# Expert layer: gates split into high and low parts before their transpose, experts spread in twos on row halves of the array

**Trace summary.** One profiled execution on the slowest core, in us unless ns is written; L12 is line 12 of the kernel. 1 busy time (PEld: TensorE's weight loads), 2 busy tenths in 40 slices (PEclk: granted clock), 3 DMA queues, 4 the chain that ended last, 5 costly groups with the idle time before them and its releaser, 6 DMA issues.

```text
span 1271.5 us, 32080 instructions
## 1 busy us (share of the span) xinstructions
PE 1152.8 (91%) x10554; PEld 941.7 (74%) x10554; DVE 986.7 (78%) x2499; ACT 771.9 (61%) x2314; POOL 568.4 (45%) x729
## 2 busy tenths in 40 slices
PE   3888886789898869999999999999999997999997
PEld 3555554688888747777777777777777766999997
DVE  6688885588888777778788778787877876788885
ACT  2445553222222249888989888899888894344342
POOL 2777775444444554444545445445444342011112
PEclk9999998799999989999999999999999998999999
DMA  8000000000000000000000000000000000000000
GB/s 282 10 2 0 0 1 2 1 2 1 0 1 0 1 1 2 1 2 1 2 2 1 0 0 0 0 0 0 0 0 0 2 1 1 6 13 12 8 12 19
DMA packets 14303, 12.32 MB, mean 10 GB/s; under 512 B 1778, under 2 KB 12564, under 8 KB 13972
## 3 DMA queue, kind: packets, MB, share of 16 engines
q1 hardware_dynamic: 14228, 11.34, 2.9%
HBM read 9.24 MB, written 2.10 MB: 9 GB/s over the span
## 4 chain that ended last, share of the span: by engine, by line
PE 56%; DVE 14%; issue 8%; POOL 4%; ACT 1%; DVEq 1%; POOLq 0%; ACTq 0%
PE bank L191 14%; PE bank L976 10%; PE bank L1041 10%; PE bank L1070 10%; PE bank L1083 5%; PE bank L840 4%; POOL rstd L365 2%; DVE stat L298 2%; DVE hT L1230 1%; DVE gg L1222 1%; PE bank L795 1%; DVE yn L314 1%; POOL X L370 1%; DVE mv L303 1%; DVE fh_hi L1191 1%
## 5 line engine op out<-in xcount | busy, mean ns | idle before, releaser
L993 ACT ACTIVATE work<-bank,work 128x256 f32<-128x256 f32 x512 | 236.0, 474 | 60.0 <-DVE work L985 59.2
L985 DVE TENSOR_REDUCE work<-bank 128x2 f32<-128x512 f32 x256 | 164.0, 682 | 113.2 <-PE bank L976 113.2
L1007 POOL TENSOR_TENSOR work<-work 128x512 f32<-128x512 f32 x64 | 66.7, 1041 | 279.0 <-DVE work L1001 279.0
L959 POOL TENSOR_TENSOR work<-work 128x512 f32<-128x512 f32 x128 | 164.3, 1284 | 30.2 <-DVE work L951 15.8
L1013 ACT ACTIVATE work<-work 128x256 f32<-128x256 f32 x384 | 161.7, 509 | 0.0
L1041 PE MATMUL bank<-ident,work 128*128 128x128 f32 x1024 | 141.9, 279 | 5.1 <-DVE work L949 1.6
L1041 PEld LDWEIGHTS bank<-ident,work 128*128 128x128 f32 x1024 | 111.7, 141 | 38.5 <-issue 19.9
L1070 PE MATMUL bank<-work 128*64 128x256 f32 x1024 | 138.5, 392 | 0.5 <-DVE work L1056 0.5
L840 PE MATMUL bank<-WrT,moe_work 128*128 128x128 f32 x1024 | 137.4, 278 | 0.7 <-POOL moe_work L817 0.7
L363 POOL TENSOR_SCALAR ve<-mv 128x2 f32<-128x2 f32 x128 | 28.6, 223 | 240.1 <-DVE mv L303 240.1
L976 PE MATMUL bank<-work 32*128 32x256 f32 x2048 | 130.4, 391 | 2.6 <-ACT work L993 1.6
(11 more groups left out here) (176 smaller groups left out, 2903.9 us busy)
## 6 DMA issues: line engine op xcount, KB each, us to landing
X<-in_x SPq DMA_DIRECT2D x4, 512.0 KB, 5.9
wF<-in_L_ffn_h_w SPq DMA_DIRECT2D x2, 1024.0 KB, 9.7
out<-X SPq DMA_DIRECT2D x16, 128.0 KB, 1.8
w_qkv<-in_L_attn_w_qkv SPq DMA_DIRECT2D x1, 1536.0 KB, 9.2
WrT<-in_L_ffn_Wr SPq DMA_DIRECT2D x1, 1024.0 KB, 5.1
w_out<-in_L_attn_w_out SPq DMA_DIRECT2D x1, 512.0 KB, 10.5
wF<-in_L_ffn_w_w SPq DMA_DIRECT2D x2, 256.0 KB, 8.5
rope_sin<-in_rope_sin SPq DMA_DIRECT2D x1, 256.0 KB, 3.2
```

Source lines behind the costliest of these rows:

```text
L959: nc.gpsimd.tensor_tensor((QT if kind == "q" else KT)[:, p, a, :], rc[:, ru % 2, :], rs_[:, ru % 2, :], ALU.add).then_inc(c_rope, 1)
L985: nc.vector.tensor_reduce(nmax[:, QUAD * a + j, :], SB_[j][:, :].rearrange("p (t k) -> p t k", t=T), AX.X, ALU.max, negate=True).then_inc( ...
L993: ins = nc.scalar.activation(pr[:, a % 2, j, t, :], SB_[j][:, t * LEN:(t + 1) * LEN], ACT.Exp, bias=nmax[:, h, t:t + 1], accum_out=psum_[: ...
```

**Timings so far.**

| | us |
|---|---|
| device time, median of 3 | 1272.51 |
| profiled execution, its own time | 1273.35 |
| its span | 1271.5 |
| PE busy over the span | 1152.8 (91%) |
| DVE busy over the span | 986.7 (78%) |
| 320 to 360 us: PE / DVE / ACT / POOL busy of 40 us | 35.77 / 33.43 / 9.28 / 20.15 |
| 360 to 400 us: PE / DVE / ACT / POOL busy of 40 us | 35.89 / 33.98 / 9.28 / 18.62 |

**Reference program.**

```python
def _L0_ffn_ref(u, centroids, expert_biases, Wr, br, Ws, bs):
    s = softmax(einsum('bsd,ed->bse', u, centroids) + expert_biases)
    topk_vals, topk_idx = top_k(s, 2)
    g_topk = sum(one_hot(topk_idx, 16) * topk_vals[..., None], axis=-2)
    xe = einsum('bsd,eod->bseo', u, Wr) + br
    routed = einsum('bse,bseo->bso', g_topk, xe)
    shared = (einsum('bsd,eod->bso', u, Ws) + sum(bs, axis=0)) / 2
    return u + routed + shared
# x is [16, 256, 128]; x = x + layernorm(_L0_ffn_ref(layernorm(x), ...))
```

**Patch.** The gates are summed over the two choices into gf, rounded into ghi, and laid down as ghi and gf - ghi in adjoining columns, twice (in both halves of 64 columns), before the transpose; gT then holds both parts after ScalarE's copy. The subtraction on VectorE behind that copy, its place in MOE_ORDER and its semaphore b_lo are gone; what waited for it waits for ScalarE's copy (b_gs). A spread now serves two pairs: the matmuls alternate between rows 0 to 63 and rows 64 to 127 of gT and of the selector, each with 64 rows, and write to two banks. TensorE issues these after pairs 1, 3, 5 and 7 in place of one after every pair. The experts that make up a pair are renumbered by pair_expert.

```diff
--- before.py
+++ after.py
@@ -79,6 +79,7 @@
         ysb = sb("ysb", [P, T, E])
         la_qkv = sb("la_qkv", [P, 3 * E])
         la_out = sb("la_out", [P, E])
+        ghi = sb("ghi", [P, T, EXPERTS], F32R)
         centT = sb("centT", [P, EXPERTS])
         ix8 = sb("ix8", [P, T, 8], U32)
         ebias = sb("ebias", [P, EXPERTS])
@@ -678,6 +679,7 @@
         g2 = carve(T, 2)
         oh = carve(T, 2, EXPERTS)
         gp = carve(2, T, P)
+        gf = carve(T, EXPERTS)
         xg = carve(4, 2 * LEN)
         gs = carve(2 * LEN)
         XPAIRS = EXPERTS // 2
@@ -714,7 +716,7 @@
                 ins = nc.tensor.transpose(RB[:, 256 + t * P:256 + (t + 1) * P], gp[:, p, t, :], ident[:, :])
             ins.then_inc(b_gt, 1)
 
-        MOE_ROUTER_MARKS, MOE_ROUTER_PARTS = 10, 8
+        MOE_ROUTER_MARKS, MOE_ROUTER_PARTS = 12, 10
         MOE_EXP_PART = 4
 
         def moe_router_vector(dve, ch, i, p, part):
@@ -753,13 +755,20 @@
                 ch.need()
                 ch.mark(nc.vector.tensor_tensor(
                     oh, oh, g2.rearrange("p t (k e) -> p t k e", e=1).to_broadcast([P, T, 2, EXPERTS]), ALU.mult))
+            elif part == 7:
+                ch.need()
+                ch.mark(nc.vector.tensor_tensor(gf, oh[:, :, 0, :], oh[:, :, 1, :], ALU.add))
+            elif part == 8:
+                ch.need()
+                ch.mark(nc.vector.tensor_copy(ghi[:, :, :], gf))
             else:
                 ch.need()
                 dve.wait_ge(b_gt, reached(i - 1))
-                one, two = (oh[:, :, k, :].rearrange("p t (o e) -> p t o e", o=1).to_broadcast([P, T, 2, EXPERTS])
-                            for k in range(2))
-                nc.vector.tensor_tensor(gp[:, p, :, 0:64].rearrange("p t (o e) -> p t o e", o=2)[:, :, :, 0:EXPERTS],
-                                        one, two, ALU.add).then_inc(b_g, 1)
+                full, high = (a.rearrange("p t (o e) -> p t o e", o=1).to_broadcast([P, T, 2, EXPERTS])
+                              for a in (gf, ghi[:, :, :]))
+                halves = gp[:, p, :, :].rearrange("p t (o e) -> p t o e", o=2)
+                nc.vector.tensor_copy(halves[:, :, :, 0:EXPERTS], high)
+                nc.vector.tensor_tensor(halves[:, :, :, EXPERTS:2 * EXPERTS], full, high, ALU.subtract).then_inc(b_g, 1)
 
         def moe_router_scalar(act, i, p):
             act.wait_ge(b_nm, i + 1)
@@ -777,24 +786,26 @@
             act.wait_ge(b_sh, reached(i - 1))
             nc.scalar.activation(gT[:, p, :], RB[:, 256:256 + LEN], ACT.Copy).then_inc(b_gs, 1)
 
-        def moe_low_vector(dve, i, p):
-
-            dve.wait_ge(b_gs, i + 1)
-            nc.vector.tensor_tensor(gT[32:64, p, :], RB[32:64, 256:256 + LEN], gT[32:64, p, :], ALU.subtract)\
-                .then_inc(b_lo, 1)
-
-        def moe_spread_tensor(pe, i, p, k):
-
-            if k == 0:
-                pe.wait_ge(b_lo, i + 1)
-            if k % 4 == FAR:
-                pe.wait_ge(b_ge, reached(far_done(i, k) - 1))
-            else:
-                pe.wait_ge(b_xg, reached(pairs_done(i, k) - 3))
+        def pair_expert(k, e):
+
+            return 4 * (k // 2) + 2 * e + k % 2
+
+        def moe_spread_tensor(pe, i, p, m):
+
+            if m == 0:
+                pe.wait_ge(b_gs, i + 1)
+            for k in (2 * m, 2 * m + 1):
+                if k % 4 == FAR:
+                    pe.wait_ge(b_ge, reached(far_done(i, k) - 1))
+                else:
+                    pe.wait_ge(b_xg, reached(pairs_done(i, k) - 3))
             for e in range(2):
-                ins = nc.tensor.matmul(XB[k % 4][:, e * LEN:(e + 1) * LEN], sel[:, 2 * k + e, :], gT[:, p, :],
-                                       start=True, stop=True)
-            ins.then_inc(b_gk, 1)
+                for k in (2 * m, 2 * m + 1):
+                    rows = slice(64 * (k % 2), 64 * (k % 2) + 64)
+                    ins = nc.tensor.matmul(XB[k % 4][:, e * LEN:(e + 1) * LEN], sel[rows, pair_expert(k, e), :],
+                                           gT[rows, p, :], start=True, stop=True)
+                    if e == 1:
+                        ins.then_inc(b_gk, 1)
 
         def moe_scaled_vector(dve, i, k):
 
@@ -837,13 +848,13 @@
             for e in range(2):
                 for t in range(T):
                     x_ = xg[:, k % 4, e * LEN + t * P:e * LEN + (t + 1) * P]
-                    ins = nc.tensor.matmul(moe_y(p)[:, t, :], x_, WrT[:, (2 * k + e) * E:(2 * k + e + 1) * E],
+                    ins = nc.tensor.matmul(moe_y(p)[:, t, :], x_, WrT[:, pair_expert(k, e) * E:(pair_expert(k, e) + 1) * E],
                                            start=False, stop=(k == XPAIRS - 1 and e == 1 and t == T - 1))
             ins.then_inc(b_main, 1)
 
 
-        MOE_ORDER = (("norm", 0), ("norm", 1), ("pair", 4), ("late", 4), ("late", 5), ("late", 6), ("late", 7), ("pair", 5),
-                     ("norm", 2), ("pair", 6), ("norm", 3), ("norm", 4), ("low", 0), ("norm", 5), ("next", 0),
+        MOE_ORDER = (("norm", 0), ("norm", 1), ("pair", 4), ("late", 4), ("late", 5), ("late", 6), ("late", 7), ("late", 8), ("late", 9), ("pair", 5),
+                     ("norm", 2), ("pair", 6), ("norm", 3), ("norm", 4), ("norm", 5), ("next", 0),
                      ("early", 0), ("norm", 6), ("norm", 7), ("early", 1), ("next", 1), ("early", 2), ("norm", 8),
                      ("early", 3), ("next", 2))
 
@@ -1283,8 +1294,8 @@
             sp.dma_start(la_qkv[:, :], w["L0_attn_W_qkv"]).then_inc(s_w[LA], 16)
             sp.dma_start(la_out[:, :], w["L0_attn_W_out"]).then_inc(s_w[LA], 16)
             sp.wait_ge(s_brz, 1)
-            for dst, src in ((br[0:EXPERTS, :], w["L0_ffn_br"]), (br[32:32 + EXPERTS, :], w["L0_ffn_br"]),
-                             (br[64:66, :], w["L0_ffn_bs"])):
+            for dst, src in ((br[0:EXPERTS, :], w["L0_ffn_br"]), (br[EXPERTS:2 * EXPERTS, :], w["L0_ffn_br"]),
+                             (br[32:34, :], w["L0_ffn_bs"])):
                 sp.dma_start(dst, src).then_inc(s_br, 16)
             for dst, src in ((centT[:, :], w["L0_ffn_centroids"]), (WrT[:, :], w["L0_ffn_Wr"]),
                              (WsT[:, :, :], w["L0_ffn_Ws"]),
@@ -1336,7 +1347,7 @@
                 if i_is(i, 2):
                     nc.gpsimd.memset(gp.rearrange("p a t e -> p (a t e)"), 0.0).then_inc(s_gp, 1)
                     pool.wait_ge(s_gp, 1)
-                    nc.gpsimd.memset(gp[:, :, :, 64:66], 0.5).then_inc(s_gp, 1)
+                    nc.gpsimd.memset(gp[:, :, :, 32:34], 0.5).then_inc(s_gp, 1)
                     pool.wait_ge(s_const, 16 * 7)
                     nc.gpsimd.tensor_copy(sel[:, :, :], own[:, :].rearrange("p (e o) -> p e o", o=1)
                                           .to_broadcast([P, EXPERTS, P])).then_inc(s_sel, 1)
@@ -1502,7 +1513,6 @@
             for k in range(len(n1)):
                 run_piece(1, n1, k, SEQS - 1, 1)
 
-            moe_low_vector(dve, 0, 0)
             for k in range(FAR):
                 moe_scaled_vector(dve, 0, k)
             rch.begin(1)
@@ -1524,8 +1534,6 @@
                         moe_router_vector(dve, rch, i + 1, 1 - p, part)
                     if what == "pair":
                         moe_scaled_vector(dve, i, part)
-                    if what == "low" and not i_is(i, SEQS - 1):
-                        moe_low_vector(dve, i + 1, 1 - p)
                     if what == "next" and not i_is(i, SEQS - 1):
                         moe_scaled_vector(dve, i + 1, part)
             over_sequences(dve, moe_step)
@@ -1788,8 +1796,8 @@
             pe.wait_ge(s_wsh, 2)
             pe.wait_ge(s_sel, 1)
             pe.wait_ge(s_brlo, 1)
-            for k in range(4):
-                moe_spread_tensor(pe, 0, 0, k)
+            for m in range(2):
+                moe_spread_tensor(pe, 0, 0, m)
             moe_router_tensor(pe, 1, 1)
 
             def moe_step(i, p):
@@ -1954,7 +1962,7 @@
     own = (p[:, None] // 8 == np.arange(16)[None, :]).astype(f) * f(8 ** -0.5)
     c["sm"] = np.broadcast_to(own[:, :, None], (128, 16, 9))
     c["iota"] = np.broadcast_to(np.arange(16, dtype=f)[None], (128, 16))
-    c["own"] = ((p[:, None] % 32 == np.arange(16)[None, :]) & (p[:, None] < 64)).astype(f)
+    c["own"] = ((p[:, None] % 16 == np.arange(16)[None, :]) & (p[:, None] % 64 < 32)).astype(f)
     inv = f(1.0) / np.power(f(10000.0), np.arange(0, 64, 2, dtype=f) / f(64))
     pos = np.maximum(np.arange(256) - 1, 0).astype(f)
     ang = pos[:, None] * inv[None, :].astype(f)
```

More of the change, by code:

```diff
@@ L696, in far_done @@
             return 2 * i + k // 4 + 1
-        b_z, b_nm, b_e, b_g, b_gt, b_gs, b_lo, b_sh = (
-            sem(n) for n in ("b_z", "b_nm", "b_e", "b_g", "b_gt", "b_gs", "b_lo", "b_sh"))
+        b_z, b_nm, b_e, b_g, b_gt, b_gs, b_sh = (
+            sem(n) for n in ("b_z", "b_nm", "b_e", "b_g", "b_gt", "b_gs", "b_sh"))
         b_gk, b_xg, b_ge, b_xgp, b_main = (sem(n) for n in ("b_gk", "b_xg", "b_ge", "b_xgp", "b_main"))
@@ L704, in moe_router_tensor @@
```

(6 more changed lines are left out.)

**Predicted.** VectorE was taken to set the expert stage's pace; 0.6 us of operations plus 0.1 us for the spread, 0.7 us by 14 to 15 sequences, make 10 us more: 1282.5 us expected, range 1275 to 1289.

**After the run.** New time over old: 1.0122, so slower.

The changed kernel takes 1287.61 us (median of 4 runs, 1285.33 to 1288.5) against 1272.61 us of the kernel before beside it: 15.0 us more, a ratio of 1.0122 with a 95% interval of 1.0099 to 1.0144. The profiled execution has a span of 1285.5 us, 14.0 us more than before.

What follows compares the result with a forecast made beforehand.

Steps and rivals of the forecast that it cites:

- VectorE sets the pace: Expert stage: VectorE sets the step, its own waits being for GpSimd's answers: 2.4 and 3.9 us in five sequences.
- TensorE's wait is worth nothing: Expert stage: TensorE loses its wait for the gates' split, 1.28 us a step, which is not on VectorE's path.
- the removal: Subtraction L783 on VectorE, 0.42 us, ran inside the wait for rstd; VectorE gains nothing and that wait grows.
- one interval of 12.50 us: Expert stage: sixteen sequences pass at one per 12.50 us, read from gate splits starting at 319.70 and 332.20.
- Three more small operations: VectorE's stretch without idle time: one add (L761, 0.23 us) becomes four operations, about 0.6 us more.
- about when VectorE wants it; I allow 0.1 us: Spread for pair 6 comes behind the gates' transposes and pair 3; 0.1 us allowed for this.
- may give back a microsecond by the shorter spreading: First and last sequences, where VectorE has less to do: shorter spreading may save a microsecond.
- neither is on VectorE's path: Expert stage: TensorE's lost wait (1.28 us a step) and any spreading saved by overlapping halves don't shorten VectorE's path.
- the strongest counter-case: Expert stage: TensorE is the limit, VectorE's extra 0.6 us fit idle time; about 0.6 us less per sequence, 1263 us.

**Why the prediction came out right, and where its sum was short.**

**The main cause.** Each step of the expert stage (one sequence) grew from 12.63 to 13.41 us. The change lengthens the loop of waits that sets the step, in two ways: three more small operations on VectorE, 0.59 us where it has no idle time, and spreads that come one pair of experts later than VectorE wants them. What it takes away, TensorE's wait for the low part of the gates, was worth 0.09 us a step. Each part was measured by itself: the new split of the gates alone took 1281.64 us (8.1 us more than before), the new order of the spreads, in twos over full rows, alone 1283.44 us (9.9 us more), both together with each spread over all 128 rows 1286.33 us (12.8 us more), the change as it is, with spreads on halves of 64 rows, 1287.61 us (15.0 us more than the 1272.61 us beside it).

**VectorE sets the pace in the kernel before; TensorE's wait is worth nothing.** This held. With the subtraction of the low part left out of the kernel before, TensorE's wait of 1.28 us a step for it was gone, and the step went from 12.63 to 12.54 us. Most of the waiting only moved, to ahead of the gates' transposes (3.2 us in 60 us) and the norm's (1.1 us). VectorE's wait for rstd grew from 0.78 to 1.23 us instead, as the subtraction had run inside it. The device time fell by 2.5 us (0.9979, 0.9965 to 0.9994), of which the profiled stage shows 1.0 us; the prediction gave the removal nothing. It also took one interval of 12.50 us for the step; short and long ones alternate, and the mean is 12.63 us.

**Three more small operations (the gates' sum, its rounding, and a second write) cost 0.6 us a step.** This held: from the one-hot's product to the next scaling it took 0.49 us before and 1.08 us after. With 0.09 us given back by the subtraction that should be 0.50 us a step, and the kernel with only the new split had a step of 13.13 us, 0.50 more than before.

**The term that was mis-sized: the later spreads, "about when VectorE wants it; I allow 0.1 us".** By themselves they cost 0.62 us a step. The prediction looked at pair 6 alone. Pair 4's spread is moved too, from behind pair 0 to behind pair 1, and in the kernel with only the new order VectorE waited for both, 0.34 and 0.58 us in one step. On top of the new split the order adds 13.33 - 13.13 = 0.20 us, and the halves 0.08 us more, so the term was 0.28 us in the changed kernel. That the order costs less there can have two reasons, which no run separates: VectorE is late itself by then, and the subtraction, for which TensorE waited 4.5 us in four steps ahead of the router's matmuls in the kernel with only the new order, is gone. The whole change costs 0.78 us a step against 0.7 in the prediction. That these two are so near is partly luck: the operations and the subtraction together came out 0.1 us lower than the prediction had them, the spreads 0.18 us higher.

**The first and last sequences "may give back a microsecond by the shorter spreading".** This was wrong in sign, and here lies most of what the forecast (1282.5 us, 10 us more than before) missed. Start and end of the stage cost 6.9 us together, where 10 us less 12 x 0.7 left them 1.6 us. The twelve steps between them cost 1 us more than 12 x 0.7, and the unchanged rest of the program was 2.3 us shorter in the profiles compared; that makes the 14.0 us between the two spans. The halves gave nothing back: with the spreads over all rows and otherwise the same change, the stretch from the first scaling to the first xa took 25.01 us, with halves 26.63 us, and 25.66 us in a second execution whose clock rose about as early (5.0 us after the first scaling, 4.7 us with full rows). In the first sequence VectorE has no norms to do and runs up against TensorE, so a spread that comes one pair later is waited for in full. In the changed kernel's timeline the fourth scaling (243.16) waits 3.32 us:
```profile
238.58 3.72 PE L851 MATMUL bank<-WrT,moe_work 128*128 128x128 f32 x16
...
242.23 0.79 PE L805 MATMUL bank<-gT,sel 64*128 64x256 f32 x4
...
243.16 0.69 DVE L815 TENSOR_TENSOR moe_work<-bank,XnT 128x512 f32<-128x512 f32 x1 [3.32 <-PE bank L805]
```
In the kernel before, one pair of experts and one spread were enough for it, and its timeline shows a wait of 1.22 us:
```profile
238.90 1.80 PE L840 MATMUL bank<-WrT,moe_work 128*128 128x128 f32 x8
...
240.45 0.48 PE L795 MATMUL bank<-gT,sel 128*128 128x256 f32 x2
...
241.07 0.69 DVE L804 TENSOR_TENSOR moe_work<-bank,XnT 128x512 f32<-128x512 f32 x1 [1.22 <-PE bank L795]
```
Part of the difference is the clock: in the second execution of the changed kernel that scaling waited 2.34 us. From the first scaling to the first xa the stage lost 4.7 us (3.7 us in the second execution), at its end 2.2 us. With the new order alone it was 2.9 and 1.9 us.

**TensorE's wait and its spreading, "neither is on VectorE's path": true of the kernel before, no longer of the changed one.** The chain of waits of the changed kernel runs on TensorE from the gates' transposes (325.12) without a break to the spread for pair 4 of the next sequence, and returns through VectorE's routing to the next transposes (338.43). The pieces of it, with their start and length, in part:
```profile
325.12 0.44 PE bank L716 x2
325.56 0.89 PE bank L851 x8
...
329.74 2.15 PE bank L851 x16
...
334.78 0.89 PE bank L851 x8
335.67 0.49 PE bank L805 x3
336.22 0.10 DVE moe_work L815
...
338.16 0.23 DVE moe_work L771
338.43 0.44 PE bank L716 x2
```
That is about 11.0 us on TensorE and 2.3 us on VectorE. The spread for pair 4 behind pair 1 closes this loop, and the added operations lie in it as well. So the strongest counter-case, that TensorE is really the limit, was false for the kernel before and half true for the changed one: there TensorE's time is on the chain. But the halves did not shorten it. In one passage, pair and four spreads together took 1.42 us with row halves against 1.37 us with full rows, and TensorE's part of the loop 10.92 us against 10.79 us, though the latter holds 0.18 us of waiting. With full rows the experts' matmuls are only 13.4% of the chain from 300 to 400 us, with halves 52.9% (27.5% in the kernel before). So the loop through TensorE and that through VectorE and GpSimd are nearly as long as each other, and the halves made TensorE's the longer one. The step with halves is 13.41 us, that with full rows 13.33 us. That the last 0.08 us a step come from this is argued from those rows; the device times of the two don't tell them apart.

The Trainium skill, TensorEngine Tiling (Array Packing), Key Properties, says that a change of tiling mode drains TensorE, and that different tiles can load weights and multiply in parallel. The trace is in line with both: a spread with halves starts 0.98 us after the start of the full-row pair ahead of it and not 0.81 us, and four half-row matmuls take 0.50 us and not 0.71, though the mean of one is 329 ns against 302 ns with full rows.

**What to carry to other kernels.**

A wait on the busiest engine is worth only what stands behind it in the loop that sets the step: here 1.28 us of TensorE's waiting in each step were worth 0.09 us, most of it coming back ahead of other matmuls, while 0.59 us of small operations in the stretch of VectorE that has no idle time cost 0.50 us net of those 0.09 us. Issuing two producers together delays the first of them by the work that now lies ahead of it; follow every one of the moved items to its reader, and look at the first and last passes apart, where the slack of the steady state is missing (6.9 of 16.3 us here). The costs of two parts measured alone need not add up to that of both (18.0 against 12.8 us here): both may draw on the same slack, and one part alone may leave in place what the other removes.

**What the runs showed of the hardware.**

- Matmuls that alternate between the two row halves overlap more than full-row ones: eight matmuls of spreads at half of the clock took 1.22 us and the full-row ones 2.07 us, four at full speed 0.50 and 0.71 us. Between full-row matmuls all of it was lost (1.42 against 1.37 us for a pair and its four matmuls of spreads), as the first of the halves starts 0.17 us later.
- The moment at which TensorE's granted clock went from half to full speed at the start of the stage differed between two executions of the same kernel, 7.3 and 5.0 us after the first scaling; one microsecond of the time hung on it.
